# A state-space layer and a mixture of experts on one core: routing in four parts of four units, with another order of weights, additions and the last C product

### What is the reference?

```python
def reference(x, W_in, w_conv, b_conv, W_x, W_dt, b_dt, A_log, D, W_out,
              router_w, router_bias, gate_w, up_w, down_w, sgate_w, sup_w, sdown_w):
    # x: (32, 256, 128)
    x = x + layernorm(ssm(layernorm(x)))
    x = x + layernorm(moe(layernorm(x)))
    return x

def ssm(x):                                  # D_INNER = 256, D_STATE = 16
    x_inner, z = split(x @ W_in.T)
    xc = silu(depthwise_causal_conv(x_inner, w_conv, b_conv))
    delta, B, C = split(xc @ W_x.T, [256, 272])
    delta = softplus(delta @ W_dt.T + b_dt)
    # 256 steps: state = exp(delta * A) * state + B * xc ;  y = sum_s(state * C) + xc * D
    y = selective_scan(xc, delta, B, C, -exp(A_log), D)
    return (y * silu(z)) @ W_out.T

def moe(x):                                  # 8192 tokens, 32 experts, hidden 128, top 4
    scores = softmax(x @ router_w.T + router_bias)
    w, idx = top_k(scores, 4);  w = w / w.sum()
    out = sum_k w[k] * down[idx[k]] @ (silu(gate[idx[k]] @ x) * (up[idx[k]] @ x))
    return out + (silu(x @ sgate_w.T) * (x @ sup_w.T)) @ sdown_w.T
```

### What does the change do?

There are four parts of four units in place of parts of 6, 6 and 4; with 32 tiles of padding for each part that makes 96 groups in place of 88. Parts are routed in bodies 6, 10 and 14 of the scan phase (before: 8 and 14), after chunk 5 in place of chunk 9, and the last part inside the groups as before. Rows of 11 units have a slot for their scatter in or just behind the scan phase (before: 9), beginning two products later in a body. The weights wait less: gate and up weights are waited for ahead of the first group, down weights ahead of the third, and no load of rows stands between the weights in the queue. The last product with C is made by VectorE. Additions begin at group 50 in place of 55, with eight units in the groups in place of six, and the others end at chunk 57 in place of 72.

```diff
--- before.py
+++ after.py
@@ -38,7 +38,7 @@
 NL = TPU * TOPK
 GT = 4
 
-PARTS = ((0, 6), (6, 6), (12, 4))
+PARTS = ((0, 4), (4, 4), (8, 4), (12, 4))
 NPART = len(PARTS)
 PART_OF = [q for q, (_, n) in enumerate(PARTS) for _ in range(n)]
 PART_TILES = [n * TPU * TOPK + NE for _, n in PARTS]
@@ -46,20 +46,28 @@
 FIRST_GROUP = [sum(GROUPS[:q]) for q in range(NPART)]
 ALL_GROUPS = sum(GROUPS)
 MAXT = max(n for _, n in PARTS) * TPU
-ROUTE_AT = (8, 14, UNITS + 2)
-ROUTE_CHUNK = 10
-SCATTERED_IN_SCAN = 9
+ROUTE_AT = (6, 10, 14, UNITS + 2)
+ROUTE_CHUNK = 6
+FIRST_SLOT = 2
+STAGED = 11
 EARLY = ()
 LATE = tuple(u for u in range(UNITS) if u not in EARLY)
 SHARED = EARLY + LATE
 NEARLY = len(EARLY)
-ADDED_IN_GROUPS = 6
+ADDED_IN_GROUPS = 8
 ONE_PRODUCT = 17
 EPS = 1e-5
 FIELDS, HALF, FIELD_BITS = 6, 3, 5
 REGISTERS = [-(-n // FIELDS) for n in PART_TILES]
 FIRST_REGISTER = [sum(REGISTERS[:q]) for q in range(NPART)]
-NUMBERS_AT = (12, 13)
+NUMBERS_AT = (11, 12, 13)
+NUMBERS_A_BODY = 11
+NUMBERS = [(q, n) for q in range(NPART) for n in range(REGISTERS[q])]
+LOADED_IN_SCAN = NUMBERS[:min(NUMBERS_A_BODY * len(NUMBERS_AT), sum(REGISTERS[:2]))]
+LAST_NUMBERS = FIRST_GROUP[-1] - 20
+LOADED_IN_GROUPS = {}
+for _q, _n in NUMBERS[len(LOADED_IN_SCAN):]:
+    LOADED_IN_GROUPS[LAST_NUMBERS + _n if _q == NPART - 1 else len(LOADED_IN_GROUPS)] = (_q, _n)
 EXP_LN = "natural_log_exp_and_others"
 ARENA_COLS = (A_RING + H_RING) * NP2 * UT + CQ_RING * QN * UT
 
@@ -69,9 +77,9 @@
     return 0 <= u < UNITS
 
 
-def scatter_body(v):
-
-    return ROUTE_AT[PART_OF[v]] + 1 + v - PARTS[PART_OF[v]][0]
+def scatter_slot(v):
+
+    return ROUTE_AT[PART_OF[v]] * NPAIR + FIRST_SLOT + (v - PARTS[PART_OF[v]][0]) * NPAIR
 
 
 def mamba_moe_kernel(nc, x, W_inT, w_convT, b_conv, W_x, W_xT, W_dtT, b_dt, A_log, Dv, W_outT,
@@ -115,7 +123,7 @@
         s_st = [sem(f"s_st{i}") for i in range(2)]
         s_sc = [[sem(f"s_sc{q}_{i}") for i in range(2)] for q in range(NPART)]
         s_teo = sem("s_teo")
-        s_ew, s_sw = sem("s_ew"), sem("s_sw")
+        s_ew, s_dw, s_sw = sem("s_ew"), sem("s_dw"), sem("s_sw")
 
         def scattered(v):
 
@@ -307,7 +315,7 @@
 
             s_bb, s_bx = msem("s_bb"), msem("s_bx")
             s_exp, s_scan = msem("s_exp"), msem("s_scan")
-            s_cm, s_sum = msem("s_cm"), msem("s_sum")
+            s_cm, s_cl, s_sum = msem("s_cm"), msem("s_cl"), msem("s_sum")
 
             s_yg, s_po, s_raw = msem("s_yg"), msem("s_po"), msem("s_raw")
             s_mst, s_mmv, s_mln, s_mrs, s_mo = (msem(n) for n in ("s_mst", "s_mmv", "s_mln", "s_mrs", "s_mo"))
@@ -342,18 +350,18 @@
                     return [[at[:, half * W:(half + 1) * W] for half in range(2)] for at in (PA, PB)]
                 return [[at[:, half * UT:half * UT + W] for half in range(2)] for at in RB]
 
-            s_late = [msem(f"s_late{i}") for i in range(UNITS - SCATTERED_IN_SCAN)]
+            s_late = [msem(f"s_late{i}") for i in range(UNITS - STAGED)]
             late_stage = [hsb[i // HST][:, i % HST, :].rearrange("p (j d) -> p j d", d=DM)
-                          for i in range(UNITS - SCATTERED_IN_SCAN)]
+                          for i in range(UNITS - STAGED)]
 
             def stage_of(v):
 
-                return stage[v % 2][:] if v < SCATTERED_IN_SCAN else late_stage[v - SCATTERED_IN_SCAN]
+                return stage[v % 2][:] if v < STAGED else late_stage[v - STAGED]
 
             def load_stage(eng, v):
                 eng.wait_ge(s_stx, 16 * (v + 1))
-                if v >= SCATTERED_IN_SCAN:
-                    eng.dma_start(stage_of(v), unit_rows(xn2_dram, v)).then_inc(s_late[v - SCATTERED_IN_SCAN], 16)
+                if v >= STAGED:
+                    eng.dma_start(stage_of(v), unit_rows(xn2_dram, v)).then_inc(s_late[v - STAGED], 16)
                     return
                 if v >= 2:
                     eng.wait_ge(*scattered(v - 2))
@@ -361,8 +369,8 @@
 
             def scatter_rows(pool, v, first, end):
                 if first == 0:
-                    if v >= SCATTERED_IN_SCAN:
-                        pool.wait_ge(s_late[v - SCATTERED_IN_SCAN], 16)
+                    if v >= STAGED:
+                        pool.wait_ge(s_late[v - STAGED], 16)
                     else:
                         pool.wait_ge(s_st[v % 2], 16 * (v // 2 + 1))
                 for n in range(first, end):
@@ -400,11 +408,11 @@
 
             def add_group(v):
 
-                return 55 + 58 * v // 10
+                return 50 + 63 * v // 11
 
             def add_chunk(v):
 
-                return 2 + 15 * (v - ADDED_IN_GROUPS) // 2
+                return 1 + 77 * (v - ADDED_IN_GROUPS) // 10
 
             def shared_chunk(u):
 
@@ -524,8 +532,8 @@
                                      tei[0:REGISTERS[q], :].bitcast(I32)).then_inc(s_teo, 16)
 
                 def stage_in(u):
-                    for v in range(SCATTERED_IN_SCAN):
-                        if scatter_body(v) == u + 1:
+                    for v in range(STAGED):
+                        if scatter_slot(v) // NPAIR == u + 1:
                             load_stage(sp, v)
 
                 def body(u):
@@ -573,17 +581,17 @@
                 for g in range(NX):
                     load(g)
                 sp.wait_ge(s_cm, UNITS * NPAIR - 2)
-                weights_in(WD[:, 0:NE // 2, :], downT[:, 0:NE // 2, :], s_ew)
+                weights_in(WD[:, 0:NE // 2, :], downT[:, 0:NE // 2, :], s_dw)
                 sp.wait_ge(s_sum, UNITS * NCH - NCH // 4)
                 weights_in(WGU[:, NE // 2:NE, :], gate_upT[:, NE // 2:NE, :], s_ew)
-                load_stage(sp, SCATTERED_IN_SCAN - 1)
                 sp.wait_ge(s_scan, UNITS * NCH)
                 weights_in(WGU[:, 0:NE // 2, :], gate_upT[:, 0:NE // 2, :], s_ew)
-                for v in range(SCATTERED_IN_SCAN, last - 1):
+                sp.wait_ge(s_cm, UNITS * NPAIR - 1)
+                sp.wait_ge(s_cl, 1)
+                weights_in(WD[:, NE // 2:NE, :], downT[:, NE // 2:NE, :], s_dw)
+                logits_out(last - 2)
+                for v in range(STAGED, last - 1):
                     load_stage(sp, v)
-                logits_out(last - 2)
-                sp.wait_ge(s_cm, UNITS * NPAIR)
-                weights_in(WD[:, NE // 2:NE, :], downT[:, NE // 2:NE, :], s_ew)
                 rows_out(last - 1)
                 sp.wait_ge(s_sum, UNITS * NCH)
                 for dst, src in ((sgw, sgateT), (suw, supT), (sdw, sdownT.rearrange("(m p) d -> p m d", p=P))):
@@ -627,6 +635,12 @@
             def _(pe):
                 packed = {}
 
+                def one_number(q, n):
+
+                    if n == 0:
+                        pe.wait_ge(s_teo, 16 * (q + 1))
+                    numbers(q, n, n + 1)
+
                 def numbers(q, first, end):
 
                     most = (NE - 1) * sum(1 << FIELD_BITS * i for i in range(HALF))
@@ -760,7 +774,7 @@
                     if not has(u):
                         return
                     p, h = k // NH, k % NH
-                    pe.wait_ge(s_cm, u * NPAIR + p + 1)
+                    pe.wait_ge(s_cm, min(u * NPAIR + p + 1, UNITS * NPAIR - 1))
                     for i in range(NP2):
                         t = pe.matmul(Y[h][:], idf[:], state[k % H_RING][:, i * UT:(i + 1) * UT],
                                       start=False, stop=p == NPAIR - 1 and i == NP2 - 1)
@@ -837,10 +851,9 @@
                 def early_numbers(u, i):
 
                     if u in NUMBERS_AT:
-                        if i == 0:
-                            pe.wait_ge(s_teo, 16)
-                        n = NUMBERS_AT.index(u) * 11 + i
-                        numbers(0, n, n + 1)
+                        at = NUMBERS_AT.index(u) * NUMBERS_A_BODY + i
+                        if at < len(LOADED_IN_SCAN):
+                            one_number(*LOADED_IN_SCAN[at])
 
                 def body(u):
                     broadcast(u, 2)
@@ -859,6 +872,7 @@
                     project_x(u + 1, 1, 1)
                     if u == -1:
                         combine_delta()
+                    count_picks(u)
                     broadcast(u, 6)
                     times_d(u, 1)
                     sum_states(u, 1)
@@ -876,7 +890,6 @@
                     sum_states(u, 4)
                     early_numbers(u, 4)
                     project_delta(u + 1, 0)
-                    count_picks(u)
                     broadcast(u, 10)
                     sum_states(u, 5)
                     early_numbers(u, 5)
@@ -994,19 +1007,16 @@
 
                 last, last_part = UNITS - 1, NPART - 1
                 sum_states(last, 13)
+                pe.wait_ge(s_cl, 1)
                 sum_states(last, 14)
                 sum_states(last, 15)
                 transposed2(last - 1)
                 tokens_T(0)
                 out_proj(last)
-                pe.wait_ge(s_teo, 16 * last_part)
-                pe.wait_ge(s_ew, 64)
+                pe.wait_ge(s_ew, 32)
```

(53 more changed lines are left out.)

### Where does the old version spend its time?

How to read it: one execution, slowest core, us unless ns; L and a number is a source line. 1 busy time by engine, 2 the same in 40 slices (tenths; PEclk the granted TensorE clock), 3 DMA queues, 4 the chain that set the end, 5 groups by cost and what they waited for, 6 DMA issues and landing times.

```text
span 1627.0 us, 19738 instructions
## 1 busy us (share of the span) xinstructions
PE 1421.6 (87%) x5560; PEld 812.0 (50%) x5560; DVE 1319.7 (81%) x1929; ACT 872.3 (54%) x1583; POOL 1170.2 (72%) x764
## 2 busy tenths in 40 slices
PE   5889988988988879889889886749999999999992
PEld 2334434434434334334344323338789999966652
DVE  7999999999999999999999999934553455566664
ACT  5747648648648536585575644416354444424343
POOL 1576766666666648889889876987677737777774
PEclk9999999999999989999999988979999999999996
DMA  6232332332332314242232221386667767633332
GB/s 198 105 101 106 112 129 102 111 123 106 113 116 107 125 44 149 88 156 101 85 114 87 101 80 70 116 283 176 190 194 210 205 166 206 182 90 98 91 103 73
DMA packets 172504, 207.80 MB, mean 128 GB/s; under 512 B 17650, under 2 KB 137202, under 8 KB 163698
## 3 DMA queue, kind: packets, MB, share of 16 engines
q1 hardware_dynamic: 154002, 169.28, 32.6%
q0 software_dynamic: 16384, 33.59, 7.0%
q10 hardware_dynamic: 2016, 3.67, 0.7%
HBM read 129.40 MB, written 77.07 MB: 127 GB/s over the span
## 4 chain that ended last, share of the span: by engine, by line
POOL 29%; PE 24%; issue 23%; ACT 12%; DVE 10%; SPq 1%; DMA 1%; POOLq 0%; DVEq 0%; ACTq 0%
POOL ARENA L1378 11%; POOL rows L1448 9%; POOL xs_scratch L370 6%; ACT ARENA L1173 5%; PE RB L964 5%; DVE RB L1502 4%; PE RB L988 4%; PE PAB L964 3%; PE Y L765 3%; DVE ARENA L1508 2%; PE Y L955 2%; PE Y L977 2%; PE PAB L696 2%; PE PAB L706 1%; ACT xn L1089 1%
## 5 line engine op out<-in xcount | busy, mean ns | idle before, releaser
L1378 POOL TENSOR_TENSOR ARENA<-ARENA 128x2048 f32<-128x2048 f32 x128 | 580.1, 4532 | 206.2 <-DVE ARENA L1508 204.9
L1508 DVE TENSOR_TENSOR_SCAN ARENA<-ARENA,RB 128x1024 f32<-128x1024 f32 x256 | 585.4, 2287 | 9.7 <-DVE RB L1502 0.9
L765 PE MATMUL Y<-ARENA,idf 128*128 128x512 f32 x1024 | 494.5, 606 | 15.2 <-POOL ARENA L1378 15.1
L1173 ACT ACTIVATE ARENA<-dl,Aneg 128x510 f32<-128x510 f32 x512 | 337.3, 709 | 227.6 <-DVE ARENA L1508 226.4
L1448 POOL DMA_INDIRECT rows<-ys_scratch,IDX x256 | 244.6, 956 | 107.7 <-issue 81.1
L1502 DVE TENSOR_TENSOR RB<-xc,RB 128x1024 f32<-128x1024 f32 x256 | 309.5, 1209 | 0.0
L765 PEld LDWEIGHTS Y<-ARENA,idf 128*128 128x128 f32 x1024 | 195.1, 194 | 193.3 <-issue 146.5
L746 PE MATMUL RB<-bcs,selb 96*128 96x512 bf16 x512 | 157.5, 390 | 110.9 <-DVE ARENA L1508 108.0
L746 PEld LDWEIGHTS RB<-bcs,selb 96*128 96x128 bf16 x512 | 39.3, 98 | 285.1 <-DVE ARENA L1508 202.1
L370 POOL DMA_INDIRECT xs_scratch<-stage,IDX x144 | 142.2, 988 | 37.7 <-issue 37.7
L370 POOL DMA_INDIRECT xs_scratch<-hsb,IDX x112 | 110.0, 982 | 39.7 <-issue 33.5
(11 more groups left out here) (172 smaller groups left out, 1953.6 us busy)
## 6 DMA issues: line engine op xcount, KB each, us to landing
ARENA<-c_scratch SPq DMA_DIRECT2D x64, 1024.0 KB, 4.7
xs_scratch<-zrow SPq DMA_DIRECT2D x88, 256.0 KB, 6.7
xg<-xs_scratch SPq DMA_DIRECT2D x88, 256.0 KB, 3.6
ys_scratch<-yo SPq DMA_DIRECT2D x88, 256.0 KB
xn_scratch<-xn SPq DMA_DIRECT2D x16, 256.0 KB, 2.4
xn2T_scratch<-xn2T SPq DMA_DIRECT2D x16, 256.0 KB, 2.1
ARENA<-in_gate_upT SPq DMA_DIRECT2D x2, 2048.0 KB, 9.4
rows<-ys_scratch,IDX POOLq DMA_INDIRECT x256
```

The lines of the kernel that those rows point to most:

```text
L765: t = pe.matmul(Y[h][:], idf[:], state[k % H_RING][:, i * UT:(i + 1) * UT], start=False, stop=p == NPAIR - 1 and i == NP2 - 1)
L1173: t = act.activation(a[:, i, :, 1:SEQ], dl[:, u % 2, h, :, 1:SEQ], ACT.Exp, scale=Aneg[:, h, n:n + 1])
L1378: pool.tensor_tensor(state_pair[p % (H_RING // NH)], state_pair[p % (H_RING // NH)], Cq[n % CQ_RING][:, at_c:at_c + CW].unsqueeze(1).to_br ...
L1508: dve.tensor_tensor_scan(state[k % H_RING], decay[k % A_RING], RB[k % 2][:], 0.0, ALU.mult, ALU.add).then_inc(s_scan, 1)
```

### What were the times without the change?

| | us |
|---|---|
| median of 3 runs (lowest, highest) | 1627.71 (1624.52, 1628.99) |
| the profiled execution | 1628.8 |
| its span | 1627.0 |
| busy: TensorE, VectorE, ScalarE, GpSimd | 1421.6, 1319.7, 872.3, 1170.2 |
| mean granted TensorE clock | 0.961 |
| last scan of VectorE ends | 1061.4 |
| last C product of GpSimd | 1062.49 to 1067.0 |
| second 2 MB of gate and up weights issued | 1071.47 |
| 2 MB of gate and up weights, median from issue to landing | 9.4 |
| last group's gate and up matmuls begin, shared expert begins | 1420.60, 1423.66 |
| GpSimd's wait for an addition on VectorE ahead of the third unit's gathers, to 1323 | 25.1 |

### Faster or slower?

Run time stayed within half a per cent, up by 0.18%.

The changed kernel takes 1631.08 us (median of 20 runs, 1628.93 to 1636.94), the kernel before 1628.45 us in 20 runs beside it. The ratio is 1.0018, with a 95% interval of 1.0009 to 1.0026: slower by a little, and not the 0.4% faster that was forecast. The profiled execution took 1629.2 us (span 1627.4; before 1628.8 and 1627.0).

The account below looks back on a forecast made before the run. VectorE bounds the scans, TensorE the groups, gathers the end. Routing +6, start of groups -16, groups +28, less some 4 us of waits, put TensorE's last product at 1614; adding 9 gives 1623, warmer groups 1621 us; range 1609 to 1635.

Parts of the forecast that it names:

- Routing: Scan phase: a four-unit routing costs 18 us, a six-unit one 24; three in place of two add 6 us.
- The start of the groups: Between scans and first group: down weights off that wait, gate and up weights issued as scans end, 15 to 17 us gained.
- The groups: Group stage on TensorE: one group takes 3.49 us, so eight more cost 28 us.
- a warmer start of the groups: First groups on TensorE: a slightly warmer start lowers the span from about 1623 to 1621 us.
- The gathers no longer set the end: End of the kernel: gathers start about 30 us earlier, last rows come near 1583 and no longer set the end.
- The end behind the last product: After TensorE's last product: addition, norm and store follow and take 9 us.
- 1.2 in the shared stage: Shared expert on TensorE: some 4 us of waits and low clock from late rows fall away at its end.

### Why was the prediction wrong?

**The outcome and its main cause.** The change is slower by 0.18% because the fourth part takes about as much as all the rest gives. The forecast had this balance too, but 6 us better, and the whole gain that it saw was 6 to 7 us. With three parts and every other edit kept, the kernel took 1610.3 us, ratio 0.9869 (0.9852 to 0.9885), against 1.0018 with four parts. In the two traces the fourth part is 11.8 us of scan phase (ends at 1062.2 and 1074.0) and 21.0 us of groups (336.1 and 357.1), of which 13.9 come back in the shared stage (185.1 and 171.2) and 1.6 between scans and groups.

**Routing, forecast +6 us: the step that failed, +12.5 us measured at the end of the scans.** The forecast took 24 us for a routing of six units and 18 for one of four, three in place of two. Measured over a plain body (one unit's 16 chunks without routing or scatters) of 61.3 us, the two routing bodies before cost 20.7 and 24.5 us and the three after 15.6, 19.9 and 20.4. The new ones were sized nearly right (55.9 in sum, 54 forecast); the old ones were not (45.2, 48 forecast), since the stretch that was read was the dearer of two. The dear ones have GpSimd's scatters beside them, and four parts put scatters under two of three routings. Nothing was counted for the other bodies with scatters, up to 1.8 us each; they add 2.0 us. With seven of eight scatters of the scan phase left out, these bodies fell to 61.3 or 62.2 us, the two later routings by 4 to 5 us, and the scans ended 15.6 us earlier. The scatters act through GpSimd's other work, which they make late: with them a C product (683.87 to 688.39) stands beside the second routing's one-hot, which then takes 4.76 us in place of 2.27, and in a body without routing VectorE waits 1.6 us for results that come late. In the second routing body these delays make 4.2 of the 4.4 us that the scatters cost it.

A part of a routing's cost doesn't shrink with the part: VectorE's conversion of the 128x32 counts to integers took 3.17 us in each of the three, and each time it ended 0.04 to 0.05 us behind a product on GpSimd. In the kernel before, where `first_rest` came ahead of the routing, the same operation took 0.96. With the product held back until the counts were done it took 0.19 us, but a later operation then waited 3.5 us, and the time did not fall. The Trainium skill, page "SBUF — State Buffer", section "SBUF: two separate sides", says that GpSimd and certain VectorE operations take a shared pair of ports as an exclusive lock, so that the second to come waits for the whole of the first. The traces agree with that rule: small operation and product ended together, the one-hot above ended 2.2 us behind the product beside it, while the scans, with one operand in PSUM, kept their 2.29 us beside every product.

**The start of the groups, forecast 15 to 17 us earlier behind the scans: right in size, 16.8.** The forecast gave it to the down weights, no longer waited for, and to gate and up weights issued as the scans end, without saying which edit moves the latter. With the order of the weights and the last C product as before, and the rest as changed, the first group came 21.5 us behind the scans, in place of 13.8 changed and 30.6 before. So these edits are worth 7.8 us. In the kernel before, the second 2 MB of gate and up weights were issued 10 us behind the scans, because a load of rows ahead of them in the queue waited for GpSimd's scatters until 1071.05. In the run with the old order and four parts they went out with the last scan. The new scatter slots would explain this and the other 9 us. The new order also takes that load of rows away from between the weights, so in the changed kernel either edit may be enough; this was read from the timelines, and no run tries one alone.

**The groups, forecast +28 us, and the last 2 us, taken off for a warmer start of the groups: right in size.** The spacing is 3.49 us before and after, eight of them are 27.9, and the stage grew by 25.6, so 2.3 us less. But only 0.4 of these lie at the start: the first twelve groups take 50.4 us before and 50.0 after. The next four, with the last part's routing counts in them, take 24.3 and 22.3. There the granted clock in the kernel before fell to 0.50, its level of 1.2 GHz, from 1155.7 to 1159.1, with TensorE busy throughout the four groups, and in the changed kernel it stayed at 1.00. The same eight matmuls there, before and then changed:

```profile
1157.05 2.90 PE L964 MATMUL RB<-ARENA,xgT 128*128 x8
```

```profile
1151.69 1.89 PE L977 MATMUL RB<-ARENA,xgT 128*128 x8
```

Why the clock fell in the one and not in the other stays open, so this part of the hit is luck.

**The gathers no longer set the end: right, and more than was said.** With four parts and all additions 17.5 us later the last gather started at 1607.88 in place of 1584.75, and the ratio was 1.0006 against 1.0018: not slower. The eight groups give GpSimd time to stay ahead. With three parts and the other edits kept VectorE waits 28.3 us for rows in the shared stage and passes part of that to TensorE; with four it waits for none. In the kernel before, earlier additions alone gained only 0.55% (0.9926 to 0.9964), since TensorE's last product moved from 1600.0 to 1611.1 as the end behind it shrank from 27.0 to 12.2 us.

**The end behind the last product, forecast 9 us: 11.3 measured.** Units of an earlier batch are normalised just then. VectorE has to wait for ScalarE's part of that (0.25 and 0.85 us), and takes the last unit's statistics only at 1620.12, 2.4 us behind its last sum. Timeline of the changed kernel:

```profile
1614.76 4.71 ACT L1309 ACTIVATE SH<-SH,fnm,frs 128x128 f32<-128x128 f32 x12
...
1619.49 1.28 ACT L1298 ACT_TABLE_LOAD   x1
...
1621.43 0.30 ACT L1300 ACTIVATE fln<-fmv,eps 128x4 f32<-128x4 f32 x1 [0.66 <-DVE fmv L1871]
```

In the kernel before this work was done inside the wait for gathered rows, so the 9 us read from its trace were a path without it.

**The sum.** With 6.5 us too little for the scans and 2.3 for the end, less 0.8 at the start of the groups, 0.4 in the groups (28 less 2, against 25.6) and 1.2 in the shared stage, the forecast of 1621 becomes the 1627.4 of the span. The median of the executions is 3.7 us above that: 1.8 of them lie outside the span, which the forecast took for the time, and the profiled execution was 1.9 us faster than the median.

### What carries over to other kernels?

Price a finer split by all that comes per part: padding (eight groups of 3.49 us here), the fixed work on the part, and whether each part's setup now runs beside other work that it has to wait for. Read every instance of a repeated step before taking one as its cost, here 20.7 and 24.5 us. When the end waits for gathers, an earlier consumer isn't free: placed ahead of its data in an in-order queue it stalls what stands behind it, and here 11 of 15 us came back as a later TensorE end.

### What was not expected of the hardware?

A VectorE operation on 128x32 elements took 3.17 us beside a GpSimd product and 0.19 us without it; moving the product moved the wait to an operation of 128x1024 (1.22 to 4.71 us). In the other direction, one GpSimd scatter took 2.88 us in place of about 1.0 while VectorE wrote a one-hot of 128x2048 in the second routing of the changed kernel:

```profile
688.56 2.88 POOL L378 DMA_INDIRECT xs_scratch<-stage,IDX  x1 [0.17 <-issue]
691.74 0.97 POOL L378 DMA_INDIRECT xs_scratch<-stage,IDX  x1 [0.30 <-issue]
```

The scatter ends 0.9 us behind the one-hot (685.80 to 690.56). The one-hot itself took 4.76 us beside a C product on GpSimd (683.87 to 688.39), and 2.27 in the first routing, where no scatter and no product stood beside it.
